# DLRM tower on one core: ten one-hot tables, single-sample gram matmuls, and pairs packed through memory

## The diff under test

All ten 1000-row tables are one-hot in every group, so 16 tables are gathered; the high and low parts of all ten stay resident, and loads go straight to their place. A gram matmul takes one sample: its 27 features against its 27 features, at one of four row offsets (0, 32, 64, 96) of the accumulator; 128 of them make a tile. They are issued between matmuls of the first layer (even tiles) or of the next group's first four one-hot tables (odd tiles). ScalarE copies the results of 64 samples out in one instruction of 128 partitions, and also makes the copies of transposes that VectorE made before. A group's 27 x 27 x 256 dot products are stored to a scratch in memory by four DMAs and loaded back by three, each with 9 features x 14 partners as 126 rows; weights are laid out to match on the host. The last group takes the same way, and programs are unrolled. In VectorE's program the split of the pairs of the group before stands between the seventh and the eighth one-hot table. The core of the diff, in the order DMA, TensorE, VectorE, ScalarE:

```diff
-N_ONEHOT = 7
-N_EXTRA = 2
...
+ONEHOT_TABLES = [f for f in range(N_TABLES) if TABLE_ROWS[f] == SMALL]
+N_ONEHOT = len(ONEHOT_TABLES)
...
+EARLY = 4
...
+QUADS = TILE // PACK
+HALVES = 2
+HALF = QUADS // HALVES
+GRAM_K = SLOTS * QUADS
...
+WIDTH = 14
+PAIR_F = 9
+PAIR_KT = 3
+PAIR_ROWS = PAIR_F * WIDTH
+PAIR_FROM = [0, 9, 17]
...
-            def move_pairs(moves, cols, moved):
-                for f, kt, row in moves:
-                    sp.dma_start(x1[row:row + PAIR_G - f, kt, cols], gram[f:f + 1, f:PAIR_G, cols]).then_inc(moved, 16)
...
+            def dump_gram(q):
+                sp.wait_ge(gram_copied, SLOTS * HALVES * (q + 1))
+                for s in range(PACK):
+                    dst = scratch[q % 2][:, :, s * GRAM_K:(s + 1) * GRAM_K]
+                    sp.dma_start(dst, gram[s * ROWS:s * ROWS + FEATURES, :, :]).then_inc(gram_dumped, 16)
+            def load_pairs(q):
+                sp.wait_ge(gram_dumped, 16 * PACK * (q + 1))
+                if q >= 1:
+                    sp.wait_ge(h1_made, M1 * q)
+                step = (FEATURES + 1) * GCOLS
+                rows = scratch[q % 2].rearrange("f g n -> (f g n)")
+                for kt in range(PAIR_KT):
+                    at = PAIR_FROM[kt]
+                    block = rows[at * step:(at + PAIR_F) * step].rearrange("(f n) -> f n", n=step)
+                    block = block[:, GCOLS:(WIDTH + 1) * GCOLS].rearrange("f (d n) -> f d n", n=GCOLS)
+                    sp.dma_start(x1[0:PAIR_ROWS, kt, :], block).then_inc(x1_loaded, 16)
...
-            def gram_chunk(q, b, c, first=False, final=False):
-                n = b * CHUNKS + c
-                if not (first and n < 2):
-                    pe.wait_ge(gram_copied, SLOTS * CHUNKS * q + n - 1)
-                if final and n >= 2:
-                    pe.wait_ge(blocks_copied, n - 1)
-                for k in range(CHUNK):
-                    s = (c * CHUNK + k) * PACK
-                    last = nc.tensor.matmul(ps_g[n % 2][:, k, 0:PACK * PAIR_G], featT[:, b, s:s + PACK, :],
-                                            featT[:, b, s:s + PACK, 1:FEATURES], start=True, stop=True)
-                last.then_inc(gram_made, 1)
...
+            def gram_quad(t, k):
+                n = HALVES * t + k // HALF
+                if k == 0:
+                    features_ready(t)
+                if k % HALF == 0 and n >= 2:
+                    pe.wait_ge(gram_copied, n - 1)
+                for s in range(PACK):
+                    sample = featT[:, t % SLOTS, s * QUADS + k, :]
+                    at = k % HALF * FEATURES
+                    last = nc.tensor.matmul(ps_g[n % 2][s * ROWS:s * ROWS + FEATURES, at:at + FEATURES],
+                                            sample, sample, start=True, stop=True)
+                if k % HALF == HALF - 1:
+                    last.then_inc(gram_made, 1)
...
+            def gram_and_layer1(t, q):
+                done = 0
                 for m in range(M1):
+                    layer1_begin(q, m)
+                    for kt in range(KT1):
+                        step = m * KT1 + kt
+                        due = min(QUADS, max(0, -(-QUADS * (step - 1) // (M1 * KT1 - 3))))
+                        for part in range(3):
+                            layer1_step(q, m, kt, part)
+                            if done < due:
+                                gram_quad(t, done)
+                                done += 1
+                assert done == QUADS
+            def gram_and_products(t, q):
+                done = 0
+                for i in range(EARLY):
+                    product_begin(q, i)
+                    for r in range(OH_ROWS):
+                        product_step(q, i, r)
+                        step = i * OH_ROWS + r
+                        due = min(QUADS, max(0, -(-QUADS * (step - 1) // (EARLY * OH_ROWS - 2))))
+                        while done < due:
+                            gram_quad(t, done)
+                            done += 1
+                assert done == QUADS
...
+                transpose_batch(2 * q, 0)
+                transpose_batch(2 * q, 1)
+                product(q, 4)
+                transpose_batch(2 * q, 2)
+                product(q, 5)
+                transpose_batch(2 * q, 3)
+                if q >= 2:
+                    layer3(q - 2)
+                for i in range(6, N_ONEHOT):
+                    product(q, i)
+                if q == 0:
+                    for k in range(QUADS):
+                        gram_quad(0, k)
+                    for i in range(T_BATCHES):
+                        transpose_batch(1, i)
                  else:
...
+                    if q == 1:
+                        pe.wait_ge(unit_high, units)
+                        pe.wait_ge(unit_low, units)
+                    gram_and_layer1(2 * q, q - 1)
+                    second_layer_and_transposes(2 * q + 1, q - 1)
+                if q + 1 < GROUPS:
+                    gram_and_products(2 * q + 1, q + 1)
+                else:
+                    for k in range(QUADS):
+                        gram_quad(2 * q + 1, k)
...
+                if q + 1 < GROUPS:
+                    cast_ids(q + 1)
+                if q >= 1:
+                    for i in range(3, N_ONEHOT):
+                        make_onehot(q, i)
+                        if i == 6:
+                            split_x1(q - 1)
+                if q + 1 < GROUPS:
+                    make_onehot(q + 1, 0)
+                if q >= 1:
+                    split_h1(q - 1, 0)
+                    split_h1(q - 1, 1)
+                if q + 1 < GROUPS:
+                    make_onehot(q + 1, 1)
+                if q >= 1:
+                    split_h1(q - 1, 2)
+                    split_h1(q - 1, 3)
+                split_dense(q)
+                if q + 1 < GROUPS:
+                    make_onehot(q + 1, 2)
...
-                cols = gram[:, :, b * TILE + c * CHUNK * PACK:b * TILE + (c + 1) * CHUNK * PACK]
-                cols = cols.rearrange("f g (k s) -> f s k g", s=PACK)
-                for s in range(PACK):
-                    last = nc.scalar.activation(
-                        cols[:, s, :, :], ps_g[n % 2][s * ROWS:s * ROWS + PAIR_G, :, s * PAIR_G:(s + 1) * PAIR_G],
-                        ACT.Copy)
-                last.then_inc(gram_copied, 1)
...
+            def copy_gram(t, h):
+                n = HALVES * t + h
+                act.wait_ge(gram_made, n + 1)
+                if t % SLOTS == 0 and h == 0 and t >= SLOTS:
+                    act.wait_ge(gram_dumped, 16 * PACK * (t // SLOTS))
+                at = t % SLOTS * QUADS + h * HALF
+                src = ps_g[n % 2][:, 0:HALF * FEATURES].rearrange("p (k g) -> p g k", g=FEATURES)
+                nc.scalar.activation(gram[:, :, at:at + HALF], src, ACT.Copy).then_inc(gram_copied, 1)
...
```

More of the change, by code:

```diff
@@ L66 @@
 M2 = HIDDEN2 // 128
[L70 to L87, removed]
@@ L90 @@
[L90 to L113, removed]
@@ L116, in product_banks, with pair_places @@
[L116 to L129, removed]
+PAIR_LOADS = PAIR_KT
+def pair_places(f, d):
+    if f + d < FEATURES:
+        return f, f + d
+    low, high = f + d - FEATURES, f + 1
+    return None if high - low == WIDTH else (low, high)
@@ L131, in pair_row, with accumulator_uses @@
+def pair_row(a, b):
     place = [0] + [t + 1 for t in TABLE_ORDER]
-    i, j = sorted((place[f], place[g + 1]))
+    i, j = sorted((place[a], place[b]))
     return i * (2 * FEATURES - i - 1) // 2 + j - i - 1
-def build(nc, dense_t, ids, tables, w1, w1_blocks, b1, w2, b2, w3, out):
+def accumulator_uses():
+    uses = [("product", 0, p) for p in range(EARLY_PAIRS)]
+    for q in range(GROUPS):
+        uses.append(("product", q, EARLY_PAIRS))
+        if q >= 2:
+            uses.append(("score", q - 2, 0))
+        uses += [("product", q, p) for p in range(EARLY_PAIRS + 1, PRODUCT_PAIRS)]
+        if q >= 1:
+            uses += [("h1", q - 1, m) for m in range(M1)] + [("h2", q - 1, m) for m in range(M2)]
+        if q + 1 < GROUPS:
+            uses += [("product", q + 1, p) for p in range(EARLY_PAIRS)]
+    last = GROUPS - 1
+    uses.append(("score", last - 1, 0))
+    uses += [("h1", last, m) for m in range(M1)] + [("h2", last, m) for m in range(M2)] + [("score", last, 0)]
+    return uses
@@ L137, in build @@
+USES = accumulator_uses()
+def build(nc, dense_t, ids, onehot_ids, tables, w1, b1, w2, b2, w3, scratch, out):
     fp32 = mybir.dt.float32
@@ L149, in sb, with shared, pb @@
             return ctx.enter_context(nc.sbuf_tensor(name, shape, dt))
-        def pb(name, shape):
-            return ctx.enter_context(nc.psum_tensor(name, shape, fp32))
+        def shared(name, shape):
+            with nc.sbuf_tensor(name, shape, fp32) as whole:
+                pass
+            return whole, sb(f"{name}_low", shape, fp32r)
+        def pb(name):
+            return ctx.enter_context(nc.psum_tensor(name, [128, 512], fp32))
         def sem(name):
```

(265 more changed lines are left out.)

582 lines of the change are left out of this document (153 added, 429 removed).

## The program it belongs to

```python
e = jnp.stack([tbl_0[ids[:, 0]], ..., tbl_25[ids[:, 25]]], axis=1)      # (2048, 26, 128)
combined = jnp.concatenate([dense[:, None, :], e], axis=1)              # (2048, 27, 128)
interactions = jnp.einsum('bfd,bgd->bfg', combined, combined)
z = interactions[:, iu, ju]                                             # pairs i < j: (2048, 351)
h = jnp.concatenate([z, dense], axis=1)
h = jnp.maximum(h @ W_top1 + b_top1, 0.0)                               # 479 -> 512
h = jnp.maximum(h @ W_top2 + b_top2, 0.0)                               # 512 -> 256
y = h @ W_top3                                                          # 256 -> 1
```

## The kernel as it stood

| | |
|---|---|
| time, median of 3 runs | 444.04 us (443.21 to 446.24) |
| the profiled execution: time / span | 442.51 us / 440.1 us |
| busy: TensorE matmul / weight load | 375.5 us (85%) / 359.7 us (82%) |
| busy: VectorE / ScalarE / GpSimd | 224.2 / 264.1 / 287.7 us |
| chain that ended last, by engine | GpSimd 53%, issue 18%, TensorE 13%, DMA 11% |
| mean granted TensorE clock | 0.981 of full speed |

### One profiled run, no edit

The page is one execution under the profiler, slowest core; times in us unless marked ns, Lnnn a source line. Parts: engine busy times, 40 slices in busy tenths (PEclk is TensorE's granted clock), DMA queues, the critical chain, the costliest instruction groups (busy, mean ns, idle before and its releaser), DMA issues.

```text
span 440.1 us, 8240 instructions
## 1 busy us (share of the span) xinstructions
PE 375.5 (85%) x3028; PEld 359.7 (82%) x3028; DVE 224.2 (51%) x239; ACT 264.1 (60%) x492; POOL 287.7 (65%) x307
## 2 busy tenths in 40 slices
PE   1862088998999989997999899997999799988997
PEld 1751087898999989996999789997999699988876
DVE  5776412680567136732585166804673158568700
ACT  2111567757676776577467758575675747674812
POOL 5777327777777777777777777777777777770000
PEclk9998589999999999999999999999999999999999
DMA  5457302222222222222222222222222222224000
GB/s 127 158 169 220 122 14 56 66 70 67 61 63 72 62 56 68 72 59 56 66 70 65 54 64 60 76 54 61 62 72 58 55 65 70 64 56 174 0 1 1
DMA packets 23389, 31.75 MB, mean 72 GB/s; under 512 B 9514, under 2 KB 16037, under 8 KB 23370
## 3 DMA queue, kind: packets, MB, share of 16 engines
q0 software_dynamic: 9600, 19.68, 17.1%
q1 hardware_dynamic: 11786, 9.98, 8.0%
q10 hardware_dynamic: 1984, 1.84, 1.3%
HBM read 28.94 MB, written 0.01 MB: 66 GB/s over the span
## 4 chain that ended last, share of the span: by engine, by line
POOL 53%; issue 18%; PE 13%; DMA 11%; DVE 2%; ACT 2%; SPq 0%
POOL emb L373 53%; DMA gram<-in_tbl_dram 11%; PE ps_g L414 3%; PE ps_m L486 3%; DVE emb L627 2%; PE ps_g L457 2%; PE ps_t L430 1%; PE ps_m L462 1%; PE ps_m L464 1%; PE ps_m L463 1%; PE ps_t L512 1%; DMA emb<-in_tbl_dram,ids_all 1%; ACT featT L721 0%; ACT w_high L713 0%; ACT h L787 0%
## 5 line engine op out<-in xcount | busy, mean ns | idle before, releaser
L373 POOL DMA_INDIRECT emb<-in_tbl_dram,ids_all x300 | 286.9, 956 | 107.3 <-issue 90.8
L612 DVE TENSOR_TENSOR onehot<-ps_m,row_id 128x2048 fp32r<-128x2048 f32 x58 | 130.8, 2286 | 41.9 <-PE ps_m L391 41.1
L751 ACT ACTIVATE gram<-ps_g 26x208 f32<-26x208 f32 x224 | 118.0, 527 | 27.8 <-PE ps_g L457 20.1
L457 PE MATMUL ps_g<-featT 128*128 128x104 f32 x1024 | 126.6, 277 | 8.1 <-ACT gram L751 3.0
L457 PEld LDWEIGHTS ps_g<-featT 128*128 128x128 f32 x1024 | 118.5, 192 | 14.0 <-ACT gram L751 8.0
L414 PE MATMUL ps_g<-onehot,table_high 125*128 125x256 f32 x448 | 113.8, 293 | 6.2 <-DVE table_low L684 5.1
L414 PE MATMUL ps_g<-onehot,table_low 125*128 125x256 f32 x448 | 109.1, 282 | 0.0
L414 PEld LDWEIGHTS ps_g<-onehot,table_high 125*128 125x128 f32 x448 | 85.2, 190 | 8.0 <-issue 6.3
L414 PEld LDWEIGHTS ps_g<-onehot,table_low 125*128 125x128 f32 x448 | 85.1, 190 | 0.0
L430 PE MATMUL ps_t<-ident,emb 128*128 128x128 f32 x300 | 46.2, 278 | 35.7 <-ACT featT L729 18.1
L430 PEld LDWEIGHTS ps_t<-ident,emb 128*128 128x128 f32 x300 | 33.4, 142 | 38.3 <-ACT featT L729 18.2
(11 more groups left out here) (50 smaller groups left out, 336.8 us busy)
## 6 DMA issues: line engine op xcount, KB each, us to landing
emb<-in_tbl_dram,ids_all POOLq DMA_INDIRECT x300
gram<-in_tbl_dram SPq DMA_DIRECT2D x9, 500.0 KB
w_quads<-in_w_blocks_dram ACTq DMA_DIRECT2D x1, 1792.0 KB, 7.6
gram<-in_W_top_dram SPq DMA_DIRECT2D x3, 512.0 KB, 21.6
x<-in_dense_t_dram SPq DMA_DIRECT2D x8, 128.0 KB
x<-gram SPq DMA_DIRECT2D x15, 9.0 KB
x<-gram SPq DMA_DIRECT2D x15, 8.0 KB
x<-gram SPq DMA_DIRECT2D x15, 7.0 KB
```

The lines of the kernel that those rows point to most:

```text
L373: pool.indirect_dma_start(out=emb[:, b, f, :], out_offset=None, in_=tables[GATHERED_TABLES[f]][:, :], in_offset=bass.IndirectOffsetOnAxis( ...
L457: last = nc.tensor.matmul(ps_g[n % 2][:, k, 0:PACK * PAIR_G], featT[:, b, s:s + PACK, :], featT[:, b, s:s + PACK, 1:FEATURES], start=True, ...
L612: nc.vector.tensor_tensor(onehot[:, i % ONEHOT_BUFS, :, :], ps_m[i % 2][:, 0:GCOLS].unsqueeze(1).to_broadcast([128, OH_ROWS, GCOLS]), row_ ...
L751: last = nc.scalar.activation(cols[:, s, :, :], ps_g[n % 2][s * ROWS:s * ROWS + PAIR_G, :, s * PAIR_G:(s + 1) * PAIR_G], ACT.Copy)
```

## Measured

The edit cost 47.7% of the run time.

The changed kernel took 657.24 us (654.62 to 658.83, 4 runs) against 445.01 us for the kernel before (4 runs): ratio 1.477, 95% interval 1.469 to 1.485. That is 212 us slower, where 422 us had been forecast.

What follows compares the result with a forecast made beforehand. With six fewer gathers a group, TensorE was to set the pace instead of GpSimd: 68 us to the first gram pass, seven groups of 48 us, the last shorter by 8 (328), and a 26 us tail give 422 us, range 385 to 470.

Steps and rivals of the forecast that it cites:

- the narrow matmuls were to hide: TensorE's gram: a few us more hide among wide matmuls, so 11 us a group instead of about 13.
- The term by columns loaded: TensorE's gram: if time goes by columns loaded, 27 per sample for 32, 16 us a group falls to about 13.
- the sum: Whole kernel: 68 us ahead, seven groups of 48, the last shorter by 8, and a 26 us tail give 422 us.
- The wait for the pairs: Before the eighth one-hot table: round trip near 10 us, TensorE's other work some 8, so 2 to 4 us a group stay.
- The rival: Narrow records cost some 45 ns each whatever their width: 23 us a group, about 500 us; slower by over 1%: 0.30.
- GpSimd left the path: GpSimd's gathers: 32 x 1.26 = 40 us a group, all 256 ending near 335 us; TensorE then sets the pace.
- The first gram pass: Start of the kernel: the first tables' 47 us load with its staging waits shortens; this pass ends near 68 us.
- the tail: End of the kernel: round trip and three layers, 26 us.
- the 48 of the prediction: Mid-run group: about 45 us of TensorE plus 2 to 4 us of waiting, 48 us, where a group lasted some 49.

## Afterwards

### Why the prediction was wrong

**The main cause: narrow matmuls were put between wide ones, and each way there and back cost TensorE more than a third of a microsecond, whatever the burst held.** Narrow are the gram's matmuls, 27 weight columns in one of four 32-column parts; wide are those of the one-hot tables and the first layer, 128 weight columns. In the changed kernel a step of two wide matmuls and eight narrow records took 0.62 us at the full clock, and two wides alone 0.24. With three quarters of the narrow matmuls left out, so with two records instead of eight, the step took 0.60 us, and the kernel 655.3 us against 657.2. With all the narrow matmuls in one block per tile and nothing else moved but ScalarE's copies to suit, it took 514.6 us. So 143 of the 212 us lost come from where the narrow matmuls stand.

The 32-column form is a part of that price, not all of it. Matmuls of 108 weight columns in the same places cost 0.21 us a step rather than 0.36 (0.45 and 0.60 less two wides of 0.12), and that kernel took 555.8 us, with a higher clock among the reasons. The Trainium skill has a rule for the form, in "TensorEngine Tiling (Array Packing)", Key Properties: "Changing tiling mode (not just tile) drains the TensorE". The trace agrees: the first narrow matmul starts 0.20 us behind the last wide, where a wide or a matmul of 108 columns follows after 0.12. How the rest divides between draining, weights that can't be loaded ahead, and the fp32 matmuls' own time was not tried.

**The step that failed: the narrow matmuls were to hide.** The prediction took the gram from 16 us a group to 13 by its columns, and went on: "a few us more hide among wide matmuls: I take 11 us". Nothing hid. In the one-hot stage the gram cost 20.5 - 9.7 = 10.8 us (with the narrow matmuls in a block, the one-hot part alone took 9.7), in the first-layer stage 23.8 - 5.7 = 18.1 us: 29 us a group for the 11 assumed and the 16 of before. The term by columns loaded was not the fault: in blocks, a group's two tiles took 4.5 and 5.2 us, pauses of 1.9 and 1.2 us included, so 9.7 us for the 13 estimated. The price lay in the order, which the sum took for a gain.

**The clock was not in the sum.** In the stage with the first layer TensorE showed no gap to speak of, and yet its granted clock fell from 2.4 to 1.2 GHz some 4 us into it (TensorE alone: stretch, busy, PEclk, DMA, GB/s):

```profile
357.40:361.40 4.00, 3.91 (x73) 1.00 0.05 16
361.40:381.20 19.80, 19.80 (x225) 0.51 0.01 2
```

Steps of one wide and one burst went from 0.50 to 0.75 us. Some 23 of the 32 steps run so; at 0.25 us each that makes an estimate of 6 us a group, part of the 143. With the narrow matmuls in a block, the wides of that stage had the clock at 1.00 from beginning to end; behind the group's other block, though, TensorE ran at half the clock for 6 us (264 to 270).

**The wait for the pairs was the right mechanism, too small.** VectorE and ScalarE split the stored and reloaded pairs into a high and a low part before the eighth one-hot table, so TensorE's next tables wait for memory. A round trip of 10 us, 8 us of other work and 2 to 4 us of waiting were forecast. The round trip took 12.5 us, the other work 9.8 us; but the two splits and one one-hot table behind the load, 4 us together, stand in the same chain and were left out. The wait was 7.6 us, and the first 3.6 of the 10.0 us behind it ran at half the clock (0.50). With the split moved behind the last one-hot table, and the interleaving kept, the kernel took 621.4 us: 36 us less.

**The way in which it was seen to go wrong was not what happened.** The rival was an overhead of 45 ns for each narrow record, 23 us a group, and 500 us in all. In a block a record takes 9.5 to 15 ns. That 23 us lie near the 24 us that the bursts cost at the full clock is chance.

**What held.** GpSimd left the path: 256 gathers, and 310 us idle. The first gram pass ended at 75.6 us for 68, the tail took 30 us for 26 (622.4 to 652.8 us). With the block and the later split together the kernel took 478.5 us, still 7% slower than before, and a group 51.7 us for the 48 of the prediction; so without the two losses the sum would have been nearer, and still on the wrong side. A forecast gain of 1 us a group (49 to 48) left no room for either of them. The 33 us that stay are not explained by a run.

### What to carry to other kernels

In this case small matmuls on a part of the array were cheap among their own kind (a tile's 256 records in some 5 us) and dear between full-width ones (0.38 us for eight): gather them into one block, and price the changes of form before the matmuls. When work is interleaved to fill an engine, read the distance between the starts of the neighbours, since busy time by line hides it. When a result makes a round trip, add to the transfer what follows it in program order on every engine up to the one that waits.

### What the runs showed of the hardware

- Eight narrow records in four 32-column parts cost hardly more than two: 0.62 and 0.60 us a step. The Trainium skill, in "TensorE: Matmul & The Clock Gate", Part 3, tells of matmuls on such tiles working at the same time; that six more records cost 0.02 us fits this, and no run here shows it directly.
- The granted clock fell to half while TensorE showed no gap (23.71 of 23.80 us busy, PEclk 0.59 over the stage; 19.80 of 19.80 us at 0.51): a busy engine is no proof of its clock.
- Most long runs of narrow matmuls stop once without a releaser, for up to 2.7 us: after 152 records in the changed kernel's first tile, after 206 in a later one with the narrow matmuls in a block; 15 times, 26 us in all, with the later split as well. It may be the supply of instructions: in the run with the block the only DMA packet from 238.3 to 242.8 us is one of an instruction queue, and it lands before the pause ends. That was not tried.
